# A graph-attention kernel: the one-hot of each quad of tiles written in fp32, at the end of VectorE's step

### Which function is being tuned?

```
rows, cols = edge_index                      # 400000 edges, 12500 nodes, d = 128, 8 heads of 16
q = (x[rows] @ qTrans); k = (x[cols] @ kTrans); v = (x[cols] @ vTrans)
expAtt  = exp(clip(einsum('ehd,ehd->eh', q, k), -10, 10))
attNorm = segment_sum(expAtt, rows)[rows]
res = segment_sum((expAtt / (attNorm + 1e-8))[:, :, None] * v, rows)
res = res + x
out = layernorm(res, 1e-6) * ln_scale + ln_bias
return layernorm(x + out, 1e-5)
```

### What was edited?

VectorE writes the one-hot directly in fp32, into four buffers. The bf16 one-hot, ScalarE's copy that widened it to fp32 and the bf16 identity go. TensorE transposes the fp32 one-hot and uses the same buffer for the segment sum. VectorE's one-hot moves from the place after the weighting to the end of its step, and waits for the segment sum that last read its buffer; on TensorE the segment sum moves ahead of the transposes. The first three one-hots move behind the packing of the block numbers.

```diff
-        onehot = sb("onehot", [P, 4, G * P], bf16)
-        onehot32 = sb("onehot32", [P, 2, G * P], f32)
+        onehot = sb("onehot", [P, 4, G * P], f32)
...
-            def expand(q, j, first2):
-
-                act.wait_ge(oh_ready, q + 1)
-                if not first2:
-                    act.wait_ge(seg_ready, q - 1)
-                act.activation(onehot32[:, j % 2, :], onehot[:, j % 4, :], ACT.Copy).then_inc(oh32_ready, 1)
-
...
-                act.activation(onehotT[:, j % 2, :], bank(j % 2)[:, 0:CH // 2].bitcast(bf16), ACT.Copy).then_inc(ohT_ready, 1)
+                act.activation(onehotT[:, j % 2, :], bank(j % 2), ACT.Copy).then_inc(ohT_ready, 1)
...
-                    if has(s):
-                        expand(s, j, first and j < 2)
...
-                    ins = pe.transpose(bank(j % 2)[:, t * P // 2:(t + 1) * P // 2].bitcast(bf16),
-                                       onehot[:, j % 4, t * P:(t + 1) * P], ident16[:, :])
+                    ins = pe.transpose(bank(j % 2)[:, t * P:(t + 1) * P], onehot[:, j % 4, t * P:(t + 1) * P], ident[:, :])
...
                 pe.wait_ge(w_done, q + 1)
-                pe.wait_ge(oh32_ready, q + 1)
...
-                    ins = pe.matmul(seg(j, t), onehot32[:, j % 2, t * P:(t + 1) * P], wgt[:, j % 2, t, :], start=True, stop=True)
+                    ins = pe.matmul(seg(j, t), onehot[:, j % 4, t * P:(t + 1) * P], wgt[:, j % 2, t, :], start=True, stop=True)
...
                     if has(s + 2):
                         gather_q(s + 2, j + 2, later[j], False)
+                    if has(s - 1) and not (first and j == 0):
+                        segment_sum(s - 1, j + 3, first and j <= 2)
                     if has(s + 3):
                         transposes(s + 3, j + 3, False)
-                    if has(s - 1) and not (first and j == 0):
-                        segment_sum(s - 1, j + 3, first and j <= 2)
...
                 if not first:
-                    dve.wait_ge(t_ready, q - 3)
-                    dve.wait_ge(oh32_ready, q - 3)
+                    dve.wait_ge(seg_ready, q - 3)
                 oh = onehot[:, j % 4, :].rearrange("p (g n) -> p g n", g=G)
-                dve.tensor_tensor(oh, iota16[:, :].unsqueeze(1).to_broadcast([P, G, P]),
+                dve.tensor_tensor(oh, iota32[:, :].unsqueeze(1).to_broadcast([P, G, P]),
...
                         weight(s - 1, j + 3)
-                    if has(s + 3):
-                        onehots(s + 3, j + 3, first and j == 0)
...
                     add(2)
                     add(3)
+                    if has(s + 3):
+                        onehots(s + 3, j + 3, first and j == 0)
```

More of the change, by code:

```diff
@@ L87, in build @@
         ident = sb("ident", [P, P], f32)
-        ident16 = sb("ident16", [P, P], bf16)
-        iota16 = sb("iota16", [P, P], bf16)
+        iota32 = sb("iota32", [P, P], f32)
         ones = sb("ones", [P, P], f32)
@@ L106, in build @@
         kv_out_buf = wgt[:, :, :, :].rearrange("p a b c -> p (a b c)")[:, 0:2 * KV].rearrange("p (s c) -> p s c", s=2)
-        cnt = onehot32[:, 1, 0:NB + 1]
-        thr = onehot32[:, 1, P:P + NB + 1]
+        cnt = onehot[:, 1, 0:NB + 1]
+        thr = onehot[:, 1, P:P + NB + 1]
         cnt_i = prod[:, P:2 * P].bitcast(i32)
@@ L112, in build @@
             keys[:, SIDE - QUADS:SIDE].bitcast(i32),
-            onehot32[:, :, :].rearrange("p a b -> p (a b)").bitcast(i32),
+            onehot[:, :, :].rearrange("p a b -> p (a b)").bitcast(i32)[:, 2 * G * P:4 * G * P],
             wgt[:, :, :, :].rearrange("p a b c -> p (a b c)").bitcast(i32))]
@@ L140, in build @@
         acc_zero = sem("acc_zero")
-        ring_ready, oh_ready, t_ready, ohT_ready, oh32_ready = (sem(n) for n in ("ring_ready", "onehot_ready", "transposed", "onehotT_ready", "onehot32_ready"))
+        ring_ready, oh_ready, t_ready, ohT_ready = (sem(n) for n in ("ring_ready", "onehot_ready", "transposed", "onehotT_ready"))
         q_ready, seg_ready, exp_ready = sem("q_gathered"), sem("seg_summed"), sem("exp_ready")
@@ L347, in _ @@
                                     pattern=[[-1, P]], channel_multiplier=1))
-            link(pool.tensor_copy(ident16[:, :], ident[:, :]))
             link(pool.iota(cnt_i[:, 0:P], [[2, P]], base=0, channel_multiplier=0))
-            link(pool.tensor_copy(iota16[:, :], cnt_i[:, 0:P]))
+            link(pool.tensor_copy(iota32[:, :], cnt_i[:, 0:P]))
             link(pool.iota(cnt_i[:, 0:NB + 1], [[-P, NB + 1]], base=0, channel_multiplier=0))
@@ L877, in accumulate @@
                 dve.tensor_tensor(a, a, seg(j, t), ALU.add).then_inc(acc_done, 1)
-            for q in range(3):
-                onehots(q, q, True)
             def pack(lo, hi, n):
@@ L894, in _ @@
             pack(8, QUADS, 4)
+            for q in range(3):
+                onehots(q, q, True)
             base_v = steps_v[0]
@@ L1036 @@
 _INS = ["x", "src", "dst", "L0_gnn_qTrans", "L0_gnn_kTrans", "L0_gnn_vTrans", "L0_gnn_ln_scale", "L0_gnn_ln_bias"]
-POOL_CONSTS = 10
+POOL_CONSTS = 9
 def kernel(**inputs):
```

### Where does the old version spend its time?

One profiled execution on the slowest core, in us unless ns is written; L12 is line 12 of the kernel. 1 busy time (PEld: TensorE's weight loads), 2 busy tenths in 40 slices (PEclk: granted clock), 3 DMA queues, 4 the chain that ended last, 5 costly groups with the idle time before them and its releaser, 6 DMA issues.

```text
span 5176.7 us, 88866 instructions
## 1 busy us (share of the span) xinstructions
PE 2983.2 (58%) x17001; PEld 2661.1 (51%) x17002; DVE 3795.6 (73%) x8860; ACT 1637.7 (32%) x4136; POOL 3381.6 (65%) x3288
## 2 busy tenths in 40 slices
PE   0212546666666666666666666666666666666640
PEld 0212335555556655556555555555556565555540
DVE  9999986666666666666666666666666666666668
ACT  7785432222222222222222222222222222222225
POOL 0000027777777777777777777777777777777755
PEclk9556877777777777777777777777777777777755
DMA  0000223333333333333333333333333333333363
GB/s 34 0 0 22 85 68 100 100 99 99 100 99 99 99 100 98 99 99 100 99 100 99 99 99 99 100 99 101 100 101 99 99 99 98 99 100 99 99 68 85
DMA packets 208263, 458.72 MB, mean 89 GB/s; under 512 B 53994, under 2 KB 104678, under 8 KB 208102
## 3 DMA queue, kind: packets, MB, share of 16 engines
q0 software_dynamic: 154752, 422.78, 29.3%
q1 hardware_dynamic: 53478, 35.58, 2.3%
HBM read 438.90 MB, written 19.25 MB: 89 GB/s over the span
## 4 chain that ended last, share of the span: by engine, by line
POOL 24%; issue 24%; DVE 23%; DMA 23%; PE 3%; DVEq 2%; ACT 1%; POOLq 1%; SPq 0%; ACTq 0%
POOL kv L387 24%; DMA kv<-kv_rows,ring 22%; DVE keys L720 5%; DVE keys L721 4%; DVE acc L877 4%; DVE wgt L869 2%; PE psum L642 1%; DVE att L862 1%; DVE att L857 1%; PE psum L652 1%; DVE keys L966 1%; DVE keys L736 1%; DVE keys L737 1%; DVE keys L953 1%; PE psum L586 1%
## 5 line engine op out<-in xcount | busy, mean ns | idle before, releaser
L387 POOL DMA_INDIRECT kv<-kv_rows,ring x3224 | 3270.6, 1014 | 1250.3 <-issue 923.1
L642 PE MATMUL psum<-q_nodes,onehotT 128*128 x6448 | 1276.4, 359 | 1494.9 <-ACT onehotT L507 1490.6
L642 PEld LDWEIGHTS psum<-q_nodes,onehotT 128*128 128x128 f32 x6448 | 1079.1, 253 | 1685.1 <-issue 1685.1
L853 DVE TENSOR_TENSOR prod<-kv,psum 128x512 f32<-128x512 f32 x806 | 553.9, 687 | 1188.1 <-DMA kv<-kv_rows,ring 1131.7
L652 PE MATMUL psum<-wgt,onehot 128*128 128x136 f32 x6448 | 1328.8, 369 | 8.1 <-DVE wgt L869 8.1
L652 PEld LDWEIGHTS psum<-wgt,onehot 128*128 128x128 f32 x6448 | 1197.3, 269 | 9.0 <-DVE wgt L869 9.0
L501 ACT ACTIVATE wgt<-att 128x32 f32<-128x32 f32 x806 | 184.7, 229 | 3169.2 <-DVE att L862 2510.8
L877 DVE TENSOR_TENSOR acc<-acc,psum 128x136 f32 x3224 | 939.8, 291 | 124.7 <-PE psum L652 0.7
L869 DVE TENSOR_TENSOR wgt<-kv,wgt 128x512 f32<-128x512 f32 x806 | 557.5, 692 | 38.4 <-issue 35.1
L844 DVE TENSOR_TENSOR onehot<-iota,ring 128x512 bf16<-128x512 bf16 x806 | 550.8, 684 | 0.0
L857 DVE TENSOR_REDUCE att<-prod 128x32 f32<-128x512 f32 x806 | 546.9, 679 | 0.1
(11 more groups left out here) (101 smaller groups left out, 1015.7 us busy)
## 6 DMA issues: line engine op xcount, KB each, us to landing
kv<-kv_rows,ring POOLq DMA_INDIRECT x3224
kv_rows<-wgt SPq DMA_DIRECT2D x98, 128.0 KB, 1.7
kv<-in_x SPq DMA_DIRECT2D x26, 448.0 KB, 4.2
out<-keys SPq DMA_DIRECT2D x13, 448.0 KB, 3.3
acc<-in_src SPq DMA_DIRECT2D x1, 1562.5 KB, 6.9
acc<-in_dst SPq DMA_DIRECT2D x1, 781.5 KB, 9.9
acc<-in_dst SPq DMA_DIRECT2D x1, 781.0 KB, 8.4
kv<-in_x SPq DMA_DIRECT2D x2, 384.0 KB, 3.7
```

Source lines behind the costliest of these rows:

```text
L387: pool.indirect_dma_start(kv[:, j, t, :], None, kv_dram, bass.IndirectOffsetOnAxis(ap=ring[:, j, R_IDX, t:t + 1], axis=0)).then_inc(gather ...
L642: ins = pe.matmul(bank(2 + j % 2)[:, t * D:(t + 1) * D], onehotT[:, j % 2, t * P:(t + 1) * P], q_nodes[:, bass.ds(at[t], D)], start=True, ...
L853: dve.tensor_tensor(p, kv[:, j % 4, :, 0:D], ps, ALU.mult).then_inc(chain_v, 1)
```

### What were the times without the change?

| | |
|---|---|
| time, median of 3 runs | 5186.6 us (5177.79 to 5189.24) |
| the profiled execution's own span | 5176.7 us |
| busy over the span | PE 58%, PEld 51%, DVE 73%, ACT 32%, POOL 65% |
| 1400 to 4900 us (3500 us): busy | PE 2275.62, DVE 2404.95, ACT 904.37, POOL 2691.81 us (2654 instructions) |
| the same stretch: granted TensorE clock | 0.76 |
| one-hot, VectorE, L844, bf16, x806 | 550.8 us, 684 ns each |
| widening copy, ScalarE, L494, x806 | 500.9 us, 622 ns each |
| copy of the transposed one-hot, ScalarE, L507, x806 | 466.0 us, 578 ns each |
| transposes of the one-hot, TensorE, L631, bf16, x3224 | 434.4 us, 277 ns each |

### What happened to the run time?

The kernel now needs 20.0% more time.

The changed kernel takes 6230.85 us (median; 6191.06 to 6239.57) against 5187.35 us before: a ratio of 1.2003, interval 1.1977 to 1.2028, 1043.5 us slower.

A forecast was written before the change was run, and what follows sets the result against it. The prediction took GpSimd's gathers to bound the edge loop: from 5187.35 us, 206 us saved by shorter gathers less perhaps 20 us for the circle gave 5000 us, range 4950 to 5380 us.

The forecast's parts named there:

- the circle: One-hot, transposes, copy, q gather, segment sum: 4.5 us a round at full clock, 6.8 at low, costing perhaps 20 us.
- The step that failed: the clock: On TensorE: idle times split into two of about 1 us, so more full clock than the 0.76 before.
- The slower case: Edge loop: clock stays at 0.76, about half the quads take 6.8 us, time near 5450 us; chance of slower 0.35.
- The gain that was never there: GpSimd's gathers: an fp32 one-hot stalls nothing, mean gather falls from 1.014 to about 0.95 us, saving 206 us.
- The copy that went: ScalarE's copy, 0.62 us a quad: off the path, so it gives nothing.

### Why was the prediction wrong?

**The main cause.** The changed kernel went from 5187.35 to 6230.85 us because the new one-hot closes a circle on TensorE: the one-hot waits for a segment sum that TensorE runs behind the q gather, and that q gather needs the one-hot of the step before, transposed and copied. One round of it sets the pace of a quad, 6.60 us on average against 5.27 us before, because TensorE ran it nearly always at the low clock (0.54 granted). With the segment sum put ahead of the q gather, and nothing else different, the changed kernel took 5043.14 us. With the circle kept and TensorE's idle times filled with extra matmuls, the clock was 0.92 and the time 5054.61 us in one run. So the circle costs nothing at a clock near the full one, where a round takes 4.37 us; at the low clock a round takes 6.62 us, of which 5.03 us are TensorE's work and the rest hand-offs, VectorE's one-hot and ScalarE's copy.

**The circle was seen and sized well.** The prediction had one round of it, from one one-hot to the next, at 4.5 us at the full clock and 6.8 us at the low one; the trace shows 4.37 and 6.62 us. Its pieces were near at the low clock: scaled as it said, the transposes are 1.05 us and took 1.13, the segment sum is 2.10 us and added 1.83. Every fourth quad has a longer idle time ahead of its q gather (1.54 against 0.77 us), which brings the low figure to 6.81 us.

**The step that failed: the clock.** The prediction argued that low clock had followed a 3.41 us idle time, that the circle splits TensorE's idle time into two of about 1 us, and that the full clock would thus be granted more often than the 0.76 of before. The idle times came out as said (0.85 and 0.77 us), and the clock did the opposite: it fell to 0.54, and from 3600 to 3700 us it was 0.50 with TensorE busy 72.6% of the time. Before, with one long idle time in many quads and less busy time (65%), it was 0.76. In the kernel before, the q gather, transposes and segment sum ran as one piece; the changed kernel cuts this work into two pieces with an idle time on either side. Two changes moved the clock up again: filling the idle times (0.92), and putting the segment sum ahead of the q gather (0.82), where the busy share is 68%, less than the changed kernel's 72%. So the busy share alone does not order these kernels. Nor does the sum of the idle times: TensorE was idle for 1.85 us a quad in the kernel before, nearly all in one piece, and for 0.97 and 0.90 us in the changed one. What the runs show is that the kernels with most of TensorE's idle time in one piece (the one before, the same with an fp32 one-hot, and the one with the segment sum put first) were granted 0.76 to 0.82, the changed kernel with two such pieces 0.54, and the order of the change with a bf16 one-hot, again with two, 0.60 in one run. Whether the split itself lowers the clock, and which property of the pattern does, was not settled.

The Trainium skill, "TensorE: Matmul & The Clock Gate", section "What's actually happening", says that the array is throttled by default and that activity releases it. The trace agrees: with the idle times filled the clock went from 0.54 to 0.92. The section "A second HAM failure mode: psum-queue depth-cycling" describes a kernel whose frequent short idle times between groups of matmuls keep the clock swinging between its two levels. This case agrees in kind, and goes further: with idle times of 0.85 and 0.77 us the clock stayed at 0.50 over a stretch of 100 us.

**The slower case was priced at the wrong clock.** In the prediction's slower case, half of the quads run the circle at the low clock, which gives 5450 us; that took the 0.76 of before as the worst. The arithmetic of the circle was at hand: at the low clock throughout, 6.8 us against 5.27 us is 1.53 x 806 = 1233 us more, about 6420 us. The range, 4950 to 5380 us, should have reached toward that; it left out even that 5450. The measured 6230.85 us lies just below the 6420.

**The gain that was never there.** The prediction read from one overlap that a bf16 one-hot stalls a gather and an fp32 operation does not, and counted 206 us. With the one-hot alone made fp32, the kernel took 5182.08 us against 5176.98 us, ratio 1.0 (0.999 to 1.001), and the mean gather was 1017 against 1014 ns. What holds a gather is a one-hot or a weighting, of either type, that is running when the gather starts: the gather ends 0.82 us after that operation does. In 1000 us of the kernel before, 550 gathers started under neither, and none took over 1.0 us; 207 started under one, and 146 took longer, all but those in its first 0.05 us or last 0.2 us. The one gather that the prediction read had kept its 0.95 us beside an fp32 weighting because it had started before the weighting, not because of the type. In the changed kernel the mean fell to 961 ns because fewer gathers started under such an operation (31 of 608 in 1000 us against 207 of 757), and GpSimd was then waiting anyway.

The Trainium skill, "SBUF — State Buffer", section "Who interferes with whom", states that a VectorE instruction with two inputs in SBUF contends with a GpSimd instruction that reads SBUF, through a shared read port.
**The copy that went.** ScalarE's widening copy (0.62 us a quad) was off the path, as predicted: with the segment sum put ahead of the q gather the kernel, without the copy, gained 134 us over the one before, and the shorter gathers (972 against 1014 ns) account for 135 us.

### What carries over to other kernels?

When a change adds a wait, walk the engines' fixed orders from the waiting instruction back to itself. If the walk closes within one step, price the circle at every clock that TensorE may be granted, the low one throughout included. Then look for a swap that takes the longest piece out of it: here the segment sum ahead of the q gather turned 6231 us into 5043 us. And before naming one operation's effect on another, sort the events by what was running at their start, not by overlap: one row with an overlap had shown the wrong rule, several hundred rows showed the right one.

### What was not expected of the hardware?

- More matmuls made the kernel faster: four extra ones of 128x128 per quad raised the granted clock from 0.54 to 0.92 and cut 1176 us.
- TensorE can be busy 72.6% of a stretch of 100 us with no idle time above 1.54 us and be granted 0.50 throughout, while the same engine, busy 65% with idle times of over 3 us, was granted 0.76.
- A gather that starts while a one-hot or a weighting is running, in bf16 and fp32 alike, is held: it ends 0.82 us after that operation does. So the place of such operations against the gathers' starts moved the mean gather from 1014 to 972 ns, 135 us over the run.
